# The first group's attention weights: transposed by VectorE in blocks and exchanged through memory

### What does this kernel compute?

```
memory_proj    = mem @ W_mem.T
scores         = x @ memory_proj.T / sqrt(D)            # D = 512
attn           = softmax(scores)
memory_context = attn @ memory_proj
gate           = sigmoid(concat(x, memory_context) @ W_gate.T + b_gate)
fused          = x + gate * memory_context
out            = rmsnorm(fused) * norm_w
```

### What was edited?

For group 0 VectorE now transposes the attention in blocks as for the other groups, and SyncE exchanges the blocks through DRAM (`swap_blocks(0)`), ahead of the loads of mem and x for later groups. The raw weights `wt_raw` get a buffer of their own instead of that of the blocks; `at` and the identity go. TensorE does half of the query of group 1 ahead of the weighted sums, those in the order 1, 2, 3, 0, and then the other half. VectorE and ScalarE get another order of their work around this.

```diff
@@ SyncE
             sp.dma_start(gain[:, :], norm_w.partition_broadcast(P)).then_inc(ld_gain, 16)
+            swap_blocks(0)
             sp.wait_ge(s_made, 2)
             load_mt(1)
             load_xt(2, 0)
@@ ScalarE
-            split_xt1(0)
-            split_xt1(1)
-            keep_first_at()
-            split_xt1(2)
-            split_xt1(3)
+            for c in range(DC):
+                split_xt1(c)
+            act.wait_ge(ld_wt, 16)
+            hi(wt_hi[:, :, :], wt_raw[:, :, :]).then_inc(wt_hi_done, 1)
             act.wait_ge(tc_done, 2)
             hi(tc_hi[:, 0:2, :], tc[:, 0:2, :]).then_inc(tc_hi_done, 1)
-            split_a(0, range(2))
+            keep_q(1)
+            split_a(0, 1, 1)
+            split_a(0, 0, 4)
             split_a_pair(0, 1)
-            act.wait_ge(ld_wt, 16)
-            hi(wt_hi[:, :, :], wt_raw[:, :, :]).then_inc(wt_hi_done, 1)
             split_sums(0, 1)
             act.wait_ge(tc_done, 4)
             hi(tc_hi[:, 2:4, :], tc[:, 2:4, :]).then_inc(tc_hi_done, 1)
-            keep_q(1)
             tanh(0, 0)
@@ VectorE
             normalise(0)
+            transpose_blocks(0)
+            for c in range(DC):
+                split_xt1(c)
             for k in range(EC):
                 dve.wait_ge(wa_hi_done, k + 1)
                 lo(wa_lo[:, k, :], ps_ctx[k][:, :], wa_hi[:, k, :]).then_inc(wa_lo_done, 1)
-            combine_weights(0)
-            combine_weights(1)
-            for c in range(DC):
-                split_xt1(c)
-            combine_weights(2)
+            for n in range(DC):
+                combine_weights(n)
             first_slots()
@@ VectorE, first_slots
-                split_a(0, 0)
-                split_a(0, 1)
-                sum_pair(0, 1)
-                combine_weights(3)
+                split_combined(0)
+                split_a(0, 1, 1)
                 dve.wait_ge(wt_hi_done, 1)
                 lo(wt_lo[:, :, :], wt_raw[:, :, :], wt_hi[:, :, :]).then_inc(wt_lo_done, 1)
+                split_a(0, 0, 2)
+                sum_pair(0, 1)
+                keep_q(1)
                 split_sums(0, 1)
-                split_combined(0)
-                keep_q(1)
                 split_combined(1)
@@ TensorE, stage_a
                 pe.wait_ge(ld_m, 16 * (g + 1))
-                if first:
-                    pe.wait_ge(first_at_done, 1)
-                else:
-                    pe.wait_ge(ld_swapped, QB * 16 * g)
+                pe.wait_ge(ld_swapped, QB * 16 * (g + 1))
+                if not first:
                     pe.wait_ge(e_bias_done, 2 * g - 1)
-                for b in range(GB):
+                for b in batches:
+                    if first and b == 0:
+                        pe.wait_ge(q0_done, 2)
@@ TensorE, gate_a
-                pe.wait_ge(a_lo_done, GB * g + b + 1)
+                pe.wait_ge(a_lo_done, GB * g + 2)
@@ TensorE, first_slots
-                stage_q(1, 1, first=True)
+                for c in range(DC):
+                    pe.wait_ge(xt1_lo_done, c + 1)
+                    made = half_q(0, 1, c)
+                made.then_inc(q_made, 1)
+                stage_a(0, (1, 2, 3, 0), first=True)
+                pe.wait_ge(a_lo_done, 1)
+                for c in range(DC):
+                    made = half_q(1, 1, c)
+                made.then_inc(q_made, 1)
                 pe.wait_ge(wa_lo_done, EC)
                 gate_a(0, 0)
@@ TensorE, main order
             for c in range(DC):
                 gate_x(0, 0, 0, range(c, c + 1), first=True)
-            pe.wait_ge(constants, 3)
-            first_transpose()
             gate_x(0, 0, 1, first=True)
-            stage_a(0, first=True)
             first_slots()
```

More of the change, by code:

```diff
@@ L66, in gated_cross_attention @@
         spare = sb("spare", [P, 2, QB, GB, Q])
-        at = sb("at", [P, GB, S])
         a_hi, a_lo = sb("a_hi", [P, GB, EC, S], F32R), sb("a_lo", [P, GB, EC, S], F32R)
@@ L74, in gated_cross_attention @@
         gain = sb("gain", [P, D])
-        ident = sb("ident", [P, P])
+        wt_raw = sb("wt_raw", [P, EC, D])
         xt_raw = sb("xt_raw", [P, 2, DC, GB, S])
@@ L84, in gated_cross_attention @@
         blocks, swapped = spare[:, 0], spare[:, 1]
-        wt_raw = spare[:, :, :, :, :].rearrange("p a i b n -> p a (i b n)")
         s_sum = sb("s_sum", [P, 2, 4, S])
@@ L108, in gated_cross_attention @@
         ps = [bank(f"ps{i}") for i in range(4)]
-        ps_q, ps_s, ps_t, ps_a = ps[0:2], ps[2:4], ps[0], ps
+        ps_q, ps_s, ps_a = ps[0:2], ps[2:4], ps
         ps_gate = [bank("ps_gate0"), bank("ps_gate1")]
@@ L135, in gated_cross_attention @@
         q0_done, q1_done = sem("q0_done"), sem("q1_done")
-        first_at_done = sem("first_at_done")
         tc_done, tc_hi_done, tc_lo_done = sem("tc_done"), sem("tc_hi_done"), sem("tc_lo_done")
@@ L145, in gated_cross_attention @@
         wa_made = sem("wa_made")
-        q_made, s_made, t_made, a_made = sem("q_made"), sem("s_made"), sem("t_made"), sem("a_made")
+        q_made, s_made, a_made = sem("q_made"), sem("s_made"), sem("a_made")
         gate_made, ctx_made = sem("gate_made"), sem("ctx_made")
@@ L157, in gated_cross_attention @@
         last_sq_done, last_rms_done, last_half_done = sem("last_sq_done"), sem("last_rms_done"), sem("last_half_done")
-        zeroed, constants = sem("zeroed"), sem("constants")
+        constants = sem("constants")
         def a_of(b):
@@ L191, in swap_blocks @@
             def swap_blocks(g):
-                sp.wait_ge(blocks_done, g)
+                sp.wait_ge(blocks_done, g + 1)
                 sp.dma_start(blocks_dram.rearrange("i m j b n -> (i m) j b n"), blocks[:, :, :, :]).then_inc(blocks_out, 16)
-                sp.wait_ge(blocks_out, 16 * g)
+                sp.wait_ge(blocks_out, 16 * (g + 1))
                 for j in range(QB):
@@ L265, in _ @@
             pool.memset(eps[:, :], EPS).then_inc(constants, 1)
[L266 to L270, removed]
+            pool.wait_ge(constants, 2)
             def root(g, b):
@@ L311, in softmax_pair, with split_a @@
                 last.then_inc(exp_done, 1)
[L313 to L320, removed]
+            def split_a(g, b, made):
+                act.wait_ge(a_made, GB * g + made)
+                hi(a_hi[:, b], a_of(b)).then_inc(a_hi_done, 1)
             def split_a_pair(g, j):
@@ L389, in last_slots @@
                 split_a_pair(g, 0)
-                split_a(g, (2, 3))
+                split_a(g, 2, 3)
+                split_a(g, 3, 4)
                 split_sums(g, 0)
@@ L496, in _ @@
             act.wait_ge(sq_done, B)
-            act.wait_ge(constants, 3)
+            act.wait_ge(constants, 2)
             act.activation(half_eps[:, :], half_sq[:, :], ACT.Identity, bias=eps[:, :]).then_inc(half_eps_done, 1)
@@ L559, in transpose_blocks, with split_a @@
                 dve.transpose(blocks[:, :, :, :], attn[:, :, :].rearrange("p b (j m) -> p j b m", j=QB)).then_inc(blocks_done, 1)
-            def split_a(g, b):
-                dve.wait_ge(a_hi_done, GB * g + b + 1)
+            def split_a(g, b, made):
+                dve.wait_ge(a_hi_done, GB * g + made)
                 lo(a_lo[:, b], a_of(b), a_hi[:, b]).then_inc(a_lo_done, 1)
@@ L763, in last_slots @@
                 sum_pair(g, 0)
-                split_a(g, 2)
+                split_a(g, 2, 3)
                 split_sums(g, 0)
@@ L767, in last_slots @@
                 fuse(g - 1, GB - 1, 1 - p, before)
-                split_a(g, 3)
+                split_a(g, 3, 4)
                 bias_on_p5(g, 0)
@@ L835, in chunk, with half_q, stage_q @@
                 return slice(k * P, (k + 1) * P)
-            def stage_q(g, p, first=False):
-                if first:
-                    pe.wait_ge(a_lo_done, 1)
-                else:
-                    pe.wait_ge(xt_lo_done, GB * g)
-                    pe.wait_ge(a_lo_done, GB * g - 3)
+            def half_q(k, p, c):
+                return product(ps_q[k][:, :], (w_hi[:, c, chunk(k)], w_lo[:, c, chunk(k)]),
+                               (xt_hi[:, p, c], xt_lo[:, p, c]), c == 0, c == DC - 1)
+            def stage_q(g, p):
+                pe.wait_ge(xt_lo_done, GB * g)
+                pe.wait_ge(a_lo_done, GB * g - 3)
                 for k in range(EC):
@@ L847, in stage_q @@
                     for c in range(DC):
[L848 to L851, removed]
+                        last = half_q(k, p, c)
                     last.then_inc(q_made, 1)
@@ L893, in stage_scores, with stage_a @@
                         last.then_inc(s_made, 1)
-            def first_transpose():
-                pe.wait_ge(attn_done, 1)
-                for b in range(GB):
-                    last = pe.transpose(ps_t[:, b * S:(b + 1) * S], attn[:, b, :], ident[:, :])
-                last.then_inc(t_made, 1)
-            def stage_a(g, first=False):
+            def stage_a(g, batches=range(GB), first=False):
                 pe.wait_ge(ld_m, 16 * (g + 1))
-                if first:
```

(11 more changed lines are left out.)

### What did one profiled run look like?

The page is one execution under the profiler, slowest core; times in us unless marked ns, Lnnn a source line. Parts: engine busy times, 40 slices in busy tenths (PEclk is TensorE's granted clock), DMA queues, the critical chain, the costliest instruction groups (busy, mean ns, idle before and its releaser), DMA issues.

```text
span 254.9 us, 3868 instructions
## 1 busy us (share of the span) xinstructions
PE 248.3 (97%) x1216; PEld 207.3 (81%) x1216; DVE 196.4 (77%) x379; ACT 119.8 (47%) x296; POOL 25.4 (10%) x71
## 2 busy tenths in 40 slices
PE   8999999999999999999999999999999999999991
PEld 3888888878888888888888888888888888888880
DVE  3869988886689848897688857898488976588574
ACT  3677644542536335453455436353445524344332
POOL 1000001210111101111012101111011100211131
PEclk9999999999999999999999999999999999999998
DMA  7999912426543192522824274531524242310122
GB/s 222 406 418 393 414 44 78 173 82 234 210 129 136 76 333 93 195 83 84 330 84 165 82 279 174 156 132 58 189 72 175 86 162 85 112 55 29 53 82 82
DMA packets 15997, 41.07 MB, mean 161 GB/s; under 512 B 1776, under 2 KB 5616, under 8 KB 14064
## 3 DMA queue, kind: packets, MB, share of 16 engines
q1 hardware_dynamic: 15840, 40.77, 43.1%
q10 hardware_dynamic: 144, 0.13, 0.1%
HBM read 30.67 MB, written 10.22 MB: 160 GB/s over the span
## 4 chain that ended last, share of the span: by engine, by line
PE 93%; issue 2%; DVE 2%; DMA 1%; ACT 1%; POOL 0%; POOLq 0%; DVEq 0%
PE ps_gate L831 7%; PE ps_gate L830 7%; PE ps_gate L832 7%; PE ps_gate L826 7%; PE ps_gate L824 7%; PE ps_gate L825 7%; PE ps L824 6%; PE ps L825 6%; PE ps L826 6%; PE ps L912 6%; PE ps L890 6%; PE ps_ctx L831 2%; PE ps_ctx L830 2%; PE ps_ctx L832 2%; PE ps_ctx L824 2%; PE ps_ctx L825 2%
## 5 line engine op out<-in xcount | busy, mean ns | idle before, releaser
L354 ACT ACTIVATE row<-row 128x512 f32<-128x512 f32 x30 | 19.0, 633 | 23.1 <-DVE row L611 18.7
L275 POOL TENSOR_TENSOR safe_sq<-mean_sq,eps 128x1 f32<-128x1 f32 x31 | 6.1, 197 | 219.3 <-ACT squares L347 219.3
L347 ACT ACTIVATE squares<-row 128x512 bf16<-128x512 f32 x31 | 19.6, 632 | 16.5 <-DVE row L647 16.5
L611 DVE TENSOR_TENSOR row<-ps_gate,e_sum 128x512 f32<-128x512 f32 x14 | 9.7, 692 | 20.9 <-PE ps_gate L826 20.9
L824 PE MATMUL ps_gate<-wx_hi,xt_hi 128*128 128x512 f32 x64 | 25.7, 401 | 0.0
L826 PE MATMUL ps_gate<-wx_hi,xt_lo 128*128 128x512 f32 x64 | 25.0, 391 | 0.0
L825 PE MATMUL ps_gate<-wx_lo,xt_hi 128*128 128x512 f32 x64 | 24.9, 389 | 0.0
L655 DVE SCALAR_TENSOR_TENSOR result<-row,inv_rms,gain 128x512 f32<-128x512 f32 x31 | 23.1, 745 | 2.0 <-POOL inv_rms L278 2.0
L830 PE MATMUL ps_gate<-wx_hi,xt_hi 128*128 128x512 f32 x60 | 23.3, 389 | 0.0
L831 PE MATMUL ps_gate<-wx_lo,xt_hi 128*128 128x512 f32 x60 | 23.3, 389 | 0.0
L832 PE MATMUL ps_gate<-wx_hi,xt_lo 128*128 128x512 f32 x60 | 23.3, 389 | 0.0
(11 more groups left out here) (164 smaller groups left out, 577.1 us busy)
## 6 DMA issues: line engine op xcount, KB each, us to landing
x_rows<-x_dram SPq DMA_DIRECT2D x8, 1024.0 KB, 5.1
out_dram<-result SPq DMA_DIRECT2D x31, 256.0 KB, 2.1
xt_raw<-x_t_dram SPq DMA_DIRECT2D x7, 1024.0 KB, 7.3
mt<-mem_t_dram SPq DMA_DIRECT2D x8, 512.0 KB, 3.6
m<-mem_dram SPq DMA_DIRECT2D x8, 512.0 KB, 3.3
blocks_dram<-spare SPq DMA_DIRECT2D x7, 256.0 KB, 2.0
spare<-blocks_dram SPq DMA_DIRECT2D x28, 64.0 KB, 2.0
x_rows<-head_dram SPq DMA_DIRECT2D x4, 384.0 KB, 4.9
```

The lines of the kernel that those rows point to most:

```text
L347: act.activation(squares[:, b % 2], row[:, at], ACT.Square, scale=SCALE, accum_out=mean_sq[:, b:b + 1]).then_inc(sq_done, 1)
L354: act.activation(row[:, at], row[:, at], ACT.Tanh, scale=0.5).then_inc(tanh_done, 1)
```

### How fast was the old version?

| what | before |
|---|---|
| time, median of 3 (lowest to highest) | 256.48 us (256.29 to 256.77) |
| profiled execution: its time, its span | 256.69 us, 254.9 us |
| PE, DVE, ACT busy | 97%, 77%, 47% |
| chain that ended last, PE's share | 93% |
| bytes moved by the DMA queues | 41.07 MB |

### Faster or slower?

New time over old: 1.0084, so slower.

| | before | changed |
|---|---|---|
| median of 7 runs (lowest to highest) | 256.77 us (256.29 to 257.13) | 258.55 us (258.14 to 260.26) |
| profiled execution: its time, its span | 256.69 us, 254.9 us | 258.26 us, 256.4 us |

The ratio is 1.0084, with a 95% interval of 1.0064 to 1.0104: the change made the kernel slower by 0.8%, 1.78 us by the medians.

A forecast was written before the change was run, and what follows sets the result against it. TensorE was taken to bound the stretch from 19.9 us to the next group. A wait of about 1.3 us less 0.44 us saved gave plus 0.9 us on the first median, 256.48 us: 257.4 us, range 256.3 to 258.8.

The forecast's parts named there:

- TensorE bounds the stretch: From 19.9 us to the next group TensorE runs without a hole, so only its own row moves the end.
- Store issued at 20.6 us: Group 0's exchange: store behind the opening loads lands near 24.7 us, weights about 28.0 us; TensorE asks at 26.7 us.
- the case for the other side: Opening loads drain by 22.5 us, weights arrive in time, all 0.44 us stays, end at 256.0 us.
- TensorE waits about 1.3 us: Before group 0's weighted sums TensorE waits about 1.3 us for swapped weights and saves 0.44: plus 0.9 us.
- the transposes' 0.44 us: Four transposes leave TensorE's row in group 0, which saves 0.44 us; no matmul is added.
- second brake: VectorE's first a_lo, awaited by the other half query, at 28.7 us; little of 0.44 us left even with early exchange.
- The later loads start later: VectorE reaches the next softmax one to two us later, with about 3.8 us of slack before the next weighted sums.

### Why was the prediction right in its mechanism and too low in its size?

**The main cause.** TensorE stands still for 1.6 us because the exchanged attention blocks land at 28.18 us, while it asks for them near 26.7 us. They are late because the store of the exchange, issued at 20.64 us, queues behind the opening loads of the first x rows and of the gain (1.3 MB) and lands 4.26 us later. With these two loads issued behind the exchange, and nothing else moved, the store took 2.2 us, the hole vanished, and the kernel took 256.52 us instead of 258.55 us, level with the 256.64 us of the kernel before. With the exchange made but TensorE not waiting for it, the kernel took 256.48 us.

- *TensorE bounds the stretch, so only its own row of work counts.* Right. The scores of group 1 begin 1.44 us later than before, and the span is 1.5 us longer.
- *Store issued at 20.6 us, landing near 24.7 us behind the gain; weights at about 28.0 us; TensorE asks at 26.7 us.* Right within 0.2 us: 20.64, 24.90 and 28.18 us, and a last matmul of the half query that starts at 26.34 us and ends at 26.73 us. One term of it was right by luck. The gain's landing at 24.2 us plus 0.6 us for the store's 256 KB at 420 GB/s gives the right time, but between the gain's landing and the store's the queue moved only 15 GB/s; it had run at full rate until about 22.7 us. For the same reason the case for the other side, that the weights arrive in time if the loads drain by 22.5 us, does not hold: the rate fell at about 22.7 us, and the store still landed 2.2 us after that.
- *TensorE waits about 1.3 us, net plus 0.9 us.* This is the step that failed, by the size of the wait: it cost 1.83 us. TensorE idled for 1.59 us, since the last blocks landed 0.18 us later than the 28.0 us forecast and the first matmul started 0.14 us after that landing, a term that the sum didn't have (1.3 + 0.18 + 0.14, less 0.03 us as the half query ended at 26.73 us). Another 0.24 us went to the new start: the sixteen matmuls of the sums took 2.02 us on the chain behind the hole, and 1.78 us where they followed other matmuls. In a full row each matmul of 0.39 us starts 0.23 us behind the last, so the first one overlaps its forerunner, and behind a hole it has none. With the transposes' 0.44 us taken off, 1.83 us leaves plus 1.39 us; the scores of group 1 were 1.38 us later than before, not counting the 0.06 us that were there before the change acts.
- *The transposes' 0.44 us are saved.* Right for TensorE's row. With the two loads behind the exchange, the scores begin 0.31 us earlier than in the kernel before (0.41 us in the trace, of which 0.10 us was there at 15 us already). In the times little of it was to be seen: that kernel was 0.12 us under the kernel before, within the interval.
- *VectorE's new order is a second brake, with the first lo part of the weighted sums at 28.7 us, so that little of the 0.44 us is left even with an early exchange.* Right in kind, too large in size. With the two loads behind the exchange this part came at 28.15 us, and TensorE's next matmul started at 28.20 us; that matmul took 0.36 us on the chain instead of 0.23 us, so the brake took 0.13 us. In the changed kernel the hole hid it. With TensorE's transposes put back in the new order, VectorE was held up first, TensorE waited 0.52 us, and the kernel took 257.61 us, 0.97 us more than the kernel before.
- *The later loads start later, and the next softmax comes one to two us later, within the slack.* The softmax came 2.25 us later, and it cost nothing that the chain shows: the distance from the scores to the weighted sums of group 1 is 14.76 us, and 14.72 us before.
- *The rest of the difference.* The medians differ by 1.78 us, the two profiled executions by 1.57 us. Two of the seven runs of the changed kernel took 259.7 and 260.3 us, at a mean granted clock of 0.987 where the others had 0.993 to 0.998. With the load of the next group's memory put ahead of the store, the hole grew to 3.8 us and the granted clock fell from 1.00 to 0.50 behind it. A fall like this, shorter, would explain the two, but there is no trace of them, so that is not shown.

The forecast of 257.4 us added its 0.9 us to the first median, 256.48 us. The kernel before came to 256.77 us over more runs, so 0.3 us of the distance from the forecast to the result has no meaning for the change.

### What carries over to other kernels?

A short transfer on a busy queue costs what is queued ahead of it: ask what was issued before, when that lands, and move what isn't needed soon behind the one on the path (here rows and gain, first read at 36.8 us and later in the kernel before). Moving work off the bounding engine pays only if its replacement arrives before the engine asks; 0.44 us of TensorE were traded for a trip of 8.3 us through VectorE and memory (19.90 to 28.18 us). Count a hole from start to start of the pipelined instructions, not from the end of the last busy one: 1.59 us idle cost 1.83 us here. A longer hole can cost more behind its end: the one of 3.8 us was followed by matmuls at half the granted clock, the one of 1.6 us in the trace was not. Before two traces are compared at one point, compare them ahead of the change: the three compared here, of the kernel before, the changed one and the one with the two loads behind the exchange, were up to 0.16 us apart there.

### What did the runs show of the hardware?

The landing of the same 256 KB store, issued at 20.4 to 20.6 us, took 2.2, 4.3 and 6.1 us with 1.3 MB less, the same, and 0.5 MB more issued ahead of it. The Trainium skill's page "DMA: Bandwidth & Descriptors", section "Queues, rings and completion order", says that each DMA engine takes descriptors in the order of its ring; these three landings agree with that. With the 1.3 MB ahead the queue ran at 394 GB/s until 22.7 us and then at 83 GB/s until the landing at 24.90 us.

The 64 KB loads took 1.8 to 2.4 us when only the exchange was ahead of them. The same page, section "Anatomy of one DMA — SWDGE (gpsimd) path", gives about 2.0 us of fixed cost plus the bytes at 436 GB/s, for another issuing path; by it a 256 KB store would be an estimate of 2.6 us, where this case's stores with nothing ahead of them took 2.0 to 2.2 us, which decides.

After the hole of 3.8 us TensorE's granted clock fell to 0.50, from 2.4 to 1.2 GHz. The matmuls of 0.23 us each on the chain took 0.43 us, the sixteen of the sums 3.75 us instead of 2.02 us, and the clock was back at 1.00 from 36 us on. After the hole of 1.6 us in the changed kernel's profiled execution the granted clock stayed at 1.00. The Trainium skill's page "TensorE: Matmul & The Clock Gate", section "What's actually happening", says that an idle TensorE is put at 1.2 GHz and a busy one at 2.4 GHz; both levels are seen here.
